# Perceiver block: who copies the turned scores out in the last eight attention slots, and final sums and stores by bank

**Profile.** One profiled execution on the slowest core, in us unless ns is written; L12 is line 12 of the kernel. 1 busy time (PEld: TensorE's weight loads), 2 busy tenths in 40 slices (PEclk: granted clock), 3 DMA queues, 4 the chain that ended last, 5 costly groups with the idle time before them and its releaser, 6 DMA issues. The chain is left out here.

```text
span 1141.7 us, 30521 instructions
## 1 busy us (share of the span) xinstructions
PE 1055.8 (92%) x11938; PEld 921.1 (81%) x11938; DVE 687.8 (60%) x1841; ACT 630.0 (55%) x1237; POOL 395.4 (35%) x416
## 2 busy tenths in 40 slices
PE   4799999999999999999999999986588789999997
PEld 3679889889898898888988989875366677888886
DVE  7766666666666766766666666663367344555554
ACT  1546777776767666777676676766233222322331
POOL 5233153251432523415325234111225414444441
PEclk9879999999999999999999999999799599999999
DMA  5222031230320303303113032010000014343331
GB/s 165 55 73 75 16 88 37 53 93 2 89 68 27 88 16 79 75 16 93 52 38 93 2 89 66 2 55 20 28 2 2 15 36 111 103 120 98 116 110 55
DMA packets 37729, 69.01 MB, mean 60 GB/s; under 512 B 4816, under 2 KB 29136, under 8 KB 37600
## 3 DMA queue, kind: packets, MB, share of 16 engines
q1 hardware_dynamic: 37600, 67.23, 21.6%
HBM read 66.11 MB, written 1.11 MB: 59 GB/s over the span
## 5 line engine op out<-in xcount | busy, mean ns | idle before, releaser
L895 DVE CUSTOM_DVE_ANT_0 probs<-scores,mask 128x384 f32<-128x384 f32 (+1 forms) x384 | 200.4, 572 | 142.9 <-PE scores L686 74.8
L704 PE MATMUL turned<-ident_f,probs 128*128 128x128 f32 (+1 forms) x1664 | 232.8, 278 | 18.7 <-ACT probs_t L833 17.5
L824 ACT ACTIVATE probs<-probs,neg_max 128x1601 f32<-128x1601 f32 x128 | 208.5, 1629 | 14.2 <-DVE neg_max L903 14.2
L704 PEld LDWEIGHTS turned<-ident_f,probs 128*128 128x128 f32 (+1 forms) x1664 | 182.8, 141 | 32.2 <-ACT probs_t L833 18.3
L833 ACT ACTIVATE probs_t<-turned 128x512 f32<-128x512 f32 (+1 forms) x384 | 171.4, 484 | 17.9 <-PE turned L704 17.9
L637 POOL TENSOR_TENSOR out_masked<-out_copied,group 128x512 f32<-128x512 f32 x32 | 33.3, 1040 | 290.4 <-ACT out_copied L840 290.4
L1413 PE MATMUL turned<-x_high,wgu_parts 128*128 128x512 f32 x400 | 129.3, 405 | 2.8 <-POOL wgu_parts L998 2.2
L158 POOL TENSOR_TENSOR ctx_parts<-ctx_raw,ctx_parts 128x768 fp32r<-128x768 f32 x64 | 114.9, 1796 | 5.1
L909 DVE COPY probs_t<-turned 128x512 f32<-128x512 f32 x128 | 88.2, 689 | 16.3 <-PE turned L704 14.8
L686 PE MATMUL scores<-keys_hi,queries 32*128 32x384 f32 (+1 forms) x768 | 87.2, 401 | 4.7 <-DVE neg_max_chunks L895 2.5
L1413 PEld LDWEIGHTS turned<-x_high,wgu_parts 128*128 128x128 f32 x400 | 74.2, 195 | 17.1 <-issue 2.4
(11 more groups left out here) (224 smaller groups left out, 1999.8 us busy)
## 6 DMA issues: line engine op xcount, KB each, us to landing
ctx_raw<-in_ctx_t SPq DMA_DIRECT2D x48, 384.0 KB, 3.3
mask<-in_mask SPq DMA_DIRECT2D x32, 400.2 KB, 6.1
ctx_raw<-in_ctx_t SPq DMA_DIRECT2D x16, 450.0 KB, 3.8
wgu<-in_w_gu SPq DMA_DIRECT2D x25, 256.0 KB, 3.8
combine_rows<-combine_rows SPq DMA_DIRECT2D x20, 256.0 KB, 4.0
wdn<-in_w_dn SPq DMA_DIRECT2D x25, 128.0 KB, 3.9
combine_rows<-combine_rows SPq DMA_DIRECT2D x4, 448.0 KB, 3.9
combine_rows<-combine_rows SPq DMA_DIRECT2D x4, 384.0 KB, 3.6
```

What stands on the lines that cost most here:

```text
L704: mm = pe.transpose(bank_t[g % 2][0:rows, q * P:(q + 1) * P], sm[(u // 4) % 2][u % 4][:, lt * P:lt * P + rows], ident_f[:, :])
L824: act.activation(sm[m][j][:, :], sm[m][j][:, :], ACT.Exp, bias=nmin[:, m, j:j + 1], scale=-1.0, accum_out=sums[s][:, 4 * m + j:4 * m + j + ...
L895: dve.tensor_tensor_reduce(out=sm[m][j][:, CO[c]:CO[c] + CH[c]], in0=bank_4[j][:, 0:CH[c]], in1=mk[s][:, CO[c]:CO[c] + CH[c]], scale=-1.0, ...
```

**Starting point.**

| what | value |
|---|---|
| median of 3 runs | 1141.61 us (1141.29 to 1144.72) |
| the profiled execution | 1143.5 us, its span 1141.7 us |
| TensorE matmul busy | 1055.8 us, 92% of the span |
| VectorE busy | 687.8 us, 60% |
| ScalarE busy | 630.0 us, 55% |
| ScalarE copies of turned groups (L833) | 384, 171.4 us |
| VectorE copies of turned groups (L909) | 128, 88.2 us |
| final sums of a bank (L1514) | 4, from 1135.48 us on |

**Computes.**

```python
x = x + xattn(layernorm(x), ctx_2048, mask)   # 16 items of 64 queries, 1601 keys, 16 heads of 16
x = x + attn(layernorm(x), ...)               # retention within each item, group norm, gate
x = x + ffn(layernorm(x), ...)                # 16 experts of width 176, best 4 of them, and one shared expert

# xattn
scores = einsum('bhnd,bhld->bhnl', q, k) * inv_sqrt_d + mask[:, None]
attn = softmax(scores, axis=-1)
o = einsum('bhnl,bhld->bhnd', attn, v)
return w8a8_linear(o, wo, bo)
```

**Modification.** In the slots from number 120 on (`ENDS`, the last eight of 128), VectorE copies groups 0 and 2 and ScalarE groups 1 and 3. The counts of the two semaphores of the copies are worked out by `copies_act` and `copies_dve`. At the end, the first two residual sums wait only for the last product but one, the third for an event in the middle of the last product, and four stores of 256 KB take the place of two of 512 KB.

```diff
+            ENDS = SLOTS * TILES - PAIRS
+
+            def copies_act(n):
+
+                return 3 * n - max(n - ENDS, 0)
+
+            def copies_dve(n):
+
+                return n + max(n - ENDS, 0)
...
                     if g == 0:
                         pe.wait_ge(s_exp, n + 1)
-                        after(pe, s_ta, 3 * n - 1)
+                        if n > ENDS:
+                            pe.wait_ge(s_td, copies_dve(n))
+                        else:
+                            after(pe, s_ta, copies_act(n) - 1)
                     elif g == 1:
-                        after(pe, s_ta, 3 * n)
-                    elif g == 2:
-                        pe.wait_ge(s_ta, 3 * n + 1)
+                        after(pe, s_ta, copies_act(n))
+                    elif (g == 2) == (n < ENDS):
+                        pe.wait_ge(s_ta, copies_act(n) + 1)
                     else:
-                        pe.wait_ge(s_td, n + 1)
+                        pe.wait_ge(s_td, copies_dve(n) + 1)
...
                 def pv(n, u, b, project):
...
-                    pe.wait_ge(s_ta, 3 * n + 3)
-                    pe.wait_ge(s_td, n + 1)
+                    pe.wait_ge(s_ta, copies_act(n + 1))
+                    pe.wait_ge(s_td, copies_dve(n + 1))
...
@@ ScalarE
-                        turned_out(i, u, 0)
+                        turned_out(i, u, 0 if n < ENDS else 1)
...
-                        turned_out(i, u, 2)
+                        if n < ENDS:
+                            turned_out(i, u, 2)
                         turned_out(i, u, 3)
@@ VectorE
-                        turned_out(i, u)
+                        if n < ENDS:
+                            turned_out(i, u, 1)
+                        else:
+                            turned_out(i, u, 0)
+                            turned_out(i, u, 2)
...
@@ the end, SyncE
-                for q in range(2):
-                    sp.wait_ge(s_yo, 2 * (q + 1))
-                    sp.dma_start(out.rearrange("(t p) c -> p t c", p=P)[:, 4 * q:4 * q + 4, :],
-                                 yout[:, 4 * q:4 * q + 4, :]).then_inc(s_out, 16)
-                sp.wait_ge(s_out, 32)
+                for q in range(4):
+                    sp.wait_ge(s_yo, q + 1)
+                    sp.dma_start(out.rearrange("(t p) c -> p t c", p=P)[:, 2 * q:2 * q + 2, :],
+                                 yout[:, 2 * q:2 * q + 2, :]).then_inc(s_out, 16)
+                sp.wait_ge(s_out, 64)
@@ the end, TensorE (down)
+                        if end and q == 1:
+                            mm.then_inc(ev("third_bank_done"), 1)
@@ the end, VectorE
-                dve.wait_ge(s_dn, NB * JT)
+                dve.wait_ge(s_dn, NB * JT - 1)
                 for q in range(4):
+                    if q == 2:
+                        dve.wait_ge(ev("third_bank_done"), 1)
+                    if q == 3:
+                        dve.wait_ge(s_dn, NB * JT)
                     dve.tensor_tensor(yout[:, 2 * q:2 * q + 2, :].rearrange("p t c -> p (t c)"),
                                       o_all[:, 2 * q:2 * q + 2, :].rearrange("p t c -> p (t c)"), bank_y[q][:, :],
                                       ALU.add).then_inc(s_yo, 1)
```

More of the change, by code:

```diff
@@ L829, in turned_out @@
                     act.wait_ge(s_t, 4 * n + g + 1)
-                    if g == 0:
+                    if g == (0 if n < ENDS else 1):
                         after(act, s_pv, n - 1)
@@ L903, in masked, with turned_out @@
                         dve.tensor_reduce(nmin[:, m, :], nmax[:, m, :, :], AX.X, ALU.min).then_inc(s_nm, 1)
-                def turned_out(i, u):
+                def turned_out(i, u, g):
                     n = SLOTS * i + u
-                    dve.wait_ge(s_t, 4 * n + 2)
+                    dve.wait_ge(s_t, 4 * n + g + 1)
                     after(dve, s_pv, n - 1)
-                    dve.tensor_copy(pt[u % 2][:, 4:8, :],
-                                    bank_t[1][:, :].rearrange("p (t n) -> p t n", t=4)).then_inc(s_td, 1)
+                    dve.tensor_copy(pt[u % 2][:, 4 * g:4 * g + 4, :],
+                                    bank_t[g % 2][:, :].rearrange("p (t n) -> p t n", t=4)).then_inc(s_td, 1)
                 def tokens_out(b, t, s, bank):
@@ L1381, in _, with down @@
             def _(pe):
-                def down(jn, b, n, j, first):
+                def down(jn, b, n, j, first, end=False):
                     pe.wait_ge(s_al, jn + 1)
@@ L1422, in _ @@
                 tiles_loop(pe, body)
-                down(NB * JT - 1, (JT - 1) % 2, 1, JT - 1, False)
+                down(NB * JT - 1, (JT - 1) % 2, 1, JT - 1, False, end=True)
             @blk.scalar
```

**Effect.** Change in run time: -0.57%.

| | before | after |
|---|---|---|
| median | 1141.30 us (7 runs) | 1135.31 us (7 runs, 1131.99 to 1138.08) |
| ratio, 95% interval | | 0.9943 (0.9927 to 0.9960) |
| the profiled execution, its span | 1143.5 us, 1141.7 us | 1134.72 us, 1132.9 us |
| slot 120 to the last output copy | 36.6 us | 34.4 us |
| end of the last matmul to the end of the span | 6.26 us | 3.75 us |

The kernel is faster by 0.57%, 6.0 us by the medians. The profiled executions lie 8.8 us apart, since the one of before was 2.2 us slower than its median; what they show beside the two changed places has to be looked at with care.

What follows compares the result with a forecast made beforehand. Two places, one after the other on the way to the end, were taken to add their gains unless a later stage takes them back: 1141.6 - 3.1 - 2.4 = 1136.1 us. Predicted 1136.2 us, between 1133.5 and 1140.0.

Steps and rivals of the forecast that it cites:

- The attention mechanism: Last eight attention slots: TensorE idles 1.53 us until ScalarE, after its exponential, copies group 0; VectorE can take it at once.
- The size per slot: Last eight attention slots: about 0.45 us less in each of seven, 3.0 us in all; 0.1 or so in the eighth.
- the room it was said to have: Last eight attention slots: VectorE gets 0.69 us more work a slot and has room for it.
- The end: Sums and stores after the last product: last sum ends near 1136.3, three stores move early, end about 2.4 us sooner.
- the fourth store: Last store of the kernel: issued by 1136.85, carrying 256 KB, some 0.75 us of transfer.
- The named risk: Chain behind attention: shifted start lengthens the lower-clock TensorE stretch by some 8 us, ending at 1144; slower given 0.04.

**Why the prediction was right: both places gained, though some steps of its account did not hold.**

**Main cause.** The 6.0 us have two sources. At the end 2.5 us: the time from the last matmul to the end of the span fell from 6.26 to 3.75 us, and with the end alone changed it was 3.73 us. In the last eight attention slots 2.2 us in the first two profiles, 36.6 to 34.4 us, because TensorE no longer waits behind ScalarE's exponential for the first four transposed blocks of a slot (group 0) to be copied out; VectorE copies them. On average it may be more: with the attention part alone changed the kernel was faster by 0.22% to 0.47%, 2.5 to 5.4 us. Such ratios can miss by more than their interval, though: with the early sums alone the kernel was faster by 2.2 to 5.2 us, where its end gained 1.9.

**The attention mechanism was right in six of its seven slots.** The prediction said that TensorE stands idle until ScalarE, busy with the exponential, has copied group 0, and that VectorE can free that bank at once. That is what happened: in slot 126 TensorE waits 0.34 us for the copy of group 0 in place of 1.53. In these slots it is the order that pays and not the load: when VectorE took group 2 in addition to group 1 and group 0 stayed with ScalarE, ScalarE had just as little to do, TensorE waited 1.47 us again and the ratio was 0.9990 (0.9979 to 1.0002).

**The size per slot was too high.** It was put at 0.45 us in each of seven slots, 3.0 us (seven times 0.45 is 3.15), and 0.1 us in the eighth; measured are 2.2 us in all. The slots were also said to last 4.2 to 4.8 us; in the first profile of before they lasted 3.8 to 5.4, and the last one 3.0. Four slots (120, 121, 122 and 125) gained 0.44 to 0.45 us, as computed. Slot 124 gained 0.30, slot 126 0.24, slots 123 and 127 nothing. In slot 123 the exponential comes behind ScalarE's first copy in program order, so no copy of group 0 was stuck behind it. Moving group 0 even made TensorE wait longer there, 1.19 us for VectorE in place of 0.25 for ScalarE, since VectorE was busy with the masked maxima; and when VectorE took groups 1 and 2 and left group 0, that slot took 3.39 us in place of 3.80. In slot 124 VectorE did not have the room it was said to have: four steps of the output projection's post-processing stand ahead of its copy. The timeline of VectorE, kernel after:

```profile
776.60 0.41 DVE L582 TENSOR_TENSOR o_all<-o_all,swo_b 128x256 f32<-128x256 f32 x1
777.19 0.43 DVE L585 TENSOR_TENSOR o_all<-o_all,x_tile 128x256 f32<-128x256 f32 x1 [0.17 <-DVE o_all L582]
777.72 0.43 DVE L586 BATCH_NORM_STATS2 front_stats<-o_all 128x6 f32<-128x256 f32 x1
778.25 0.18 DVE L587 BATCH_NORM_AGGREGATE front_mean_var<-front_stats 128x2 f32<-128x6 f32 x1
778.35 0.69 DVE L923 COPY probs_t<-turned 128x512 f32<-128x512 f32 x1
```

The copy starts at 778.35, and TensorE's first eight transposes had started at 776.85; TensorE then waited 1.15 us for VectorE. In slot 126 the exponential started 0.37 us after the output copy and not 0.17, which takes 0.20 us of the gain. It did so too in slot 126 of the kernel in which VectorE took groups 1 and 2; why is open.

**The end: right number, wrong account of the fourth store.** The prediction took 2.4 us and got 2.5, but it followed the last sum to a small last store. In fact the 1 MB moves without a gap from the first store on, so the end lies 4.8 to 4.9 us behind the issue of the first store: before, after, with early sums and two large stores (4.35 us from the last matmul to the end of the span), and with late sums and four small ones (5.60 us). Early sums by themselves are worth 1.9 us, small stores 0.7. By the first store the gain is 1.35 + 1.12 us, the 2.5 measured; that a reckoning by the last sum and the last store gave nearly the same number for this arrangement is luck. For the two kernels with one half of it each, that reckoning gives 3.9 and 4.9 us where 4.35 and 5.60 were measured. Over the full slices of about 0.3 us the mean rate is 341 GB/s before and after, and 340 and 343 in the two kernels with half of the end. The Trainium skill, page "DMA: Bandwidth & Descriptors", section "Where 436 GB/s comes from", puts the limit of HBM for one core at about 358 GB/s. The means agree with that; single slices read from 311 to 369.

**What the prediction did not have.** Local savings add up to 4.7 us, just inside the interval of the total, 4.6 to 8.3 us. That the forecast, a gain of 5.5 us, came so close to 6.0 is in part luck: it put the slots 0.9 us too high and left out whatever makes up the rest. Part of the rest is probably the clock. Of the five profiles with the transposes waiting on ScalarE as before, and nothing added, four had TensorE at 1.2 GHz for 3.4 to 6.8 us inside these eight slots, which then took 37.0 to 38.6 us; the first profile of before, with 36.6 us, was the exception. In both profiles with the new order the clock stayed at 2.4 GHz and the slots took 34.4 us. The Trainium skill, page "TensorE: Matmul & The Clock Gate", section "What's actually happening", says that the gate follows how busy TensorE has been. The traces agree as far as they go: TensorE was busy 1.65 of 3.50 us before the clock fell in one of them, 2.35 of 3.50 in the same part of the slot with the new order, and when the idle time was filled with repeated transposes the clock stayed up. But it stayed up as well in the first profile of before, at 1.66 of 3.50. All three profiles with less idle time were at full clock and one of five with the old idle time: the link is likely and not shown. The means, 37.8 us over the five and 34.4 over the two, lie 3.4 us apart, close to the 3.1 us by the medians with the attention part alone. It is not shown that all of this reaches the end: from slot 120 to the last matmul the profiles with half clock in these slots took 372.4 to 374.9 us, and the one without it took 375.7, because its experts started slowly; the two with the new order took 369.9 and 372.4.

**The experts' start is not part of the change.** The load of down weights that TensorE waits for there took 4.26 us in the first profile of before and 2.54 after. With the attention part alone changed it took 2.81, and with the end alone changed 3.90; from its issue to the first cast that waits for it, it was 2.8 to 4.1 us in five kernels whose attention was that of before or ordered like it, 4.5 us in the first profile of before and 2.8 after. The twelve matmuls behind it took 3.06 to 3.08 us in all seven other profiles, with either attention, and 4.47 only in the first profile of before, which was at half clock there for 3.4 us. So the slow start happened to fall into the execution profiled of before; nothing here ties it to the order of the copies.

The named risk, a chain of small stages behind the attention that runs longer at half clock, and 1144 us, did not come. TensorE ran at half clock for 13.7 us right behind the attention and for 34.1 at the end of the chain before, for 17.1 and 37.5 after; but the time from the last output copy to the store of the combine weights was 138.9 and 138.7 us. With the attention part alone changed it was 141.0 us, where the seven other profiles have 137.9 to 138.9; so this stage can take 2 us more, and one execution does not tell whether the new order has a part in that.

**What to carry to other kernels.**

Where two PSUM banks are used in turn and two engines empty them, ask which copy stands behind a long instruction in its engine's order; give the bank that is needed first to the engine that is free, and leave behind the long one the copy with the least work after it. Look at each slot by itself: where the long instruction already stands behind the first copy, or the other engine is busy just then, the exchange gives little or nothing. At the end of a kernel that writes a lot, and as long as the later stores keep the transfer without a gap, count from the issue of the first store: bring the first bytes forward before making the last ones small. And compare several profiled executions before a difference in an untouched stage is put down to the change.

**What the hardware showed that was not expected.**

TensorE's clock fell to 1.2 GHz in the middle of work that never paused for long: in the kernel with only the end changed, the longest idle times of TensorE in the 12 us before the fall were 1.53 us and 1.26 us. The slot in which it fell took 7.3 us, from 780.38 to 787.67 between two output copies, where the first profile of before, with the same instructions and the same two idle times, kept the full clock and has 5.36.
